# Host layout of x^T and the projection weights: from columns of one wide image to one 512 KB piece per slab

**Profile.** The page is one execution under the profiler, slowest core; times in us unless marked ns, Lnnn a source line. Parts: engine busy times, 40 slices in busy tenths (PEclk is TensorE's granted clock), DMA queues, the critical chain, the costliest instruction groups (busy, mean ns, idle before and its releaser), DMA issues.

```text
span 1491.7 us, 19553 instructions; the slowest of 8 cores (1487.2 to 1491.7 us)
## 1 busy us (share of the span) xinstructions
PE 1463.5 (98%) x6948; PEld 668.7 (45%) x6948; DVE 668.8 (45%) x924; ACT 254.6 (17%) x320; POOL 219.1 (15%) x198
## 2 busy tenths in 40 slices
PE   5999999999999999999999999999999999999997
PEld 2444444444444444444444444444444444444443
DVE  3853445827433544454345435443544354353213
ACT  2322233224211012002200210111011002200210
POOL 2815433742220000000000000000000000000000
PEclk9999999999999999999999999999999999999999
DMA  9967678787995367428642863575276428634511
GB/s 276 302 193 252 212 237 269 226 222 212 297 281 156 85 161 191 135 51 214 180 115 74 231 175 78 139 194 147 64 198 184 115 73 211 167 85 111 154 61 57
DMA packets 140256, 252.96 MB, mean 170 GB/s; under 512 B 75648, under 2 KB 75648, under 8 KB 140160
## 3 DMA queue, kind: packets, MB, share of 16 engines
q1 hardware_dynamic: 135552, 243.31, 58.6%
q10 hardware_dynamic: 4608, 8.39, 1.6%
HBM read 197.13 MB, written 37.75 MB: 157 GB/s over the span
## 4 chain that ended last, share of the span: by engine, by line
PE 96%; DMA 3%; SPq 1%; DVE 0%; issue 0%; POOL 0%; POOLq 0%; DVEq 0%
PE ps L549 43%; PE ps L562 22%; PE ps L473 19%; PE ps L535 7%; PE ps L571 1%; DMA xt_stage<-xt 1%; PE ps L500 1%; PE ps L604 1%; DMA q_fm<-q_ld 1%; DMA wgu<-scr_gu 1%; PE ps L523 0%; SPq L287 0%; SPq L281 0%; DVE outb L796 0%; POOL xT L1053 0%
## 5 line engine op out<-in xcount | busy, mean ns | idle before, releaser
L549 PE MATMUL ps<-ln1T,wgu 128*128 128x512 bf16 x3072 | 664.8, 379 | 3.1 <-DMA wgu<-scr_gu 3.1
L549 PEld LDWEIGHTS ps<-ln1T,wgu 128*128 128x128 bf16 x3072 | 300.4, 98 | 366.2 <-issue 4.5
L562 PE MATMUL ps<-wd_sb,h_fm 128*128 128x512 bf16 x1536 | 335.1, 379 | 0.0
L804 DVE SCALAR_TENSOR_TENSOR h_fm<-ps,silu_b 128x512 bf16<-128x512 f32 x192 | 132.8, 692 | 402.9 <-ACT silu_b L940 402.9
L940 ACT ACTIVATE silu_b<-ps,consts 128x512 bf16<-128x512 f32 x192 | 131.9, 687 | 917.5 <-PE ps L549 917.5
L562 PEld LDWEIGHTS ps<-wd_sb,h_fm 128*128 128x128 bf16 x1536 | 150.3, 98 | 181.2
L1047 POOL TENSOR_TENSOR stats<-stats,consts 128x1 f32<-128x1 f32 x64 | 35.0, 547 | 1047.7 <-DVE stats L771 1047.7
L535 PE MATMUL ps<-a_mat,q_fm 128*128 128x512 bf16 x512 | 114.6, 379 | 0.3 <-issue 0.3
L473 PE MATMUL ps<-wq_sb,xT 128*128 128x512 bf16 x512 | 113.4, 379 | 0.0
L796 DVE SCALAR_TENSOR_TENSOR outb<-ps,ln_bf 128x1024 f32<-128x1024 f32 x32 | 39.2, 1225 | 154.1 <-PE ps L562 154.1
L707 DVE TENSOR_SCALAR texp<-texp 128x1024 bf16<-128x1024 bf16 (+1 forms) x72 | 45.3, 629 | 125.7 <-ACT texp L899 119.8
(11 more groups left out here) (52 smaller groups left out, 641.7 us busy)
## 6 DMA issues: line engine op xcount, KB each, us to landing
wgu<-scr_gu SPq DMA_DIRECT2D x192, 512.0 KB, 4.8
x_f<-x SPq DMA_DIRECT2D x32, 512.0 KB, 6.3
out<-outb SPq DMA_DIRECT2D x32, 512.0 KB, 2.9
wst<-wgi SPq DMA_DIRECT2D x24, 512.0 KB, 7.0
wst<-wui SPq DMA_DIRECT2D x24, 512.0 KB, 7.0
scr_gu<-wbf SPq DMA_DIRECT2D x48, 256.0 KB, 7.1
wst<-wdi SPq DMA_DIRECT2D x24, 512.0 KB, 8.7
xt_stage<-xt SPq DMA_DIRECT2D x18, 512.0 KB, 7.4
```

The source lines that it names most:

```text
L549: mm = e.matmul(out[:, gi * 512:(gi + 1) * 512], wgu[:, m % 4, gi * D + j * 128:gi * D + (j + 1) * 128], ln1T[:, j, :], start=(j == 0), st ...
L562: mm = e.matmul(out[:, hl * 512:(hl + 1) * 512], h_fm[:, m, c * 128:(c + 1) * 128], wd[:, m, hl * 512:(hl + 1) * 512], start=(m == 0), sto ...
L804: e.scalar_tensor_tensor(h_fm[:, m, :], ps[p][:, 512:1024], INV127, silu_b[:, m % 2, :], ALU.mult, ALU.mult).then_inc(pair_free[p], 1)
```

**Timings so far.**

- time, median of 3 runs: 1493.78 us (1492.77 to 1584.26)
- the profiled execution's own time: 1493.23 us
- its span on the slowest core (the 8 cores): 1491.7 us (1487.2 to 1491.7)
- TensorE matmul busy: 1463.5 us, 98% of the span
- VectorE, ScalarE, GpSimd busy: 45%, 17%, 15%
- moved by DMA: 252.96 MB, mean 170 GB/s
- packets: 140256, of them 75648 under 512 B, 140160 under 8 KB

**Computes.**

```python
q = elu(x @ Wq.T) + 1;  k = elu(x @ Wk.T) + 1;  v = x @ Wv.T      # 16 heads of 64
KV = einsum('bshd,bshe->bhde', k, v)
out = einsum('bshd,bhde->bshe', q, KV) / (einsum('bsh d,bhd->bsh', q, k.sum(s)) + 1e-6)
x = layernorm(x + out @ Wo.T)
h = silu(x @ (w_gate/127).T) * (x @ (w_up/127).T)                 # 3072 wide, int32 weights
x = layernorm(x + h @ (w_down/127).T)
```

**Patch.** The host writes x^T as [tile, slab, 128, 1024] and Wk, Wv, Wq, Wo as [slab, 128, 1024]. Before, one slab was a block of 1024 columns out of a row of 4096 (x^T) or 8192 (weights) float32 values: 128 rows of 4 KB, 16 KB or 32 KB apart. Afterwards the same 128 rows of 4 KB follow one another in DRAM. Each slab holds the same values in the same order within a row. The destinations in SBUF, the issue order, the waits and all other engines' programs are the same. The integer weights had one piece per slab already.

```diff
-    xt_hbm = nc.dram_tensor("xt", [NT, 128, NJ * TILE], F32, kind="ExternalInput")
-    w_imgs = {n: nc.dram_tensor(n, [128, NJ * D], F32, kind="ExternalInput")
+    xt_hbm = nc.dram_tensor("xt", [NT, 4, 128, D], F32, kind="ExternalInput")
+    w_imgs = {n: nc.dram_tensor(n, [NJ, 128, D], F32, kind="ExternalInput")
               for n in ("wq", "wk", "wv", "wo")}
...
-                e.dma_start(buf, xt_hbm[t, :, s * D:(s + 1) * D]).then_inc(sem, 16)
+                e.dma_start(buf, xt_hbm[t, s]).then_inc(sem, 16)
...
-                e.dma_start(w_stage[:, n % 8, :], img[:, (n % 8) * D:(n % 8 + 1) * D]
-                            ).then_inc(d_w[n % 8], 16)
+                e.dma_start(w_stage[:, n % 8, :], img[n % 8]).then_inc(d_w[n % 8], 16)
...
-                        e.dma_start(wst[:, r, :], w_imgs["wo"][:, n * D:(n + 1) * D]
-                                    ).then_inc(d_wst[r], 16)
+                        e.dma_start(wst[:, r, :], w_imgs["wo"][n]).then_inc(d_wst[r], 16)
...
-        w_t.reshape(NJ, 128, 2, D // 2).transpose(1, 2, 0, 3).reshape(128, NJ * D))
+        w_t.reshape(4, 2, 128, 2, D // 2).transpose(3, 0, 2, 1, 4).reshape(NJ, 128, D))
...
-        "wo": _w_img(np.ascontiguousarray(Wo.T)),
+        "wo": np.ascontiguousarray(Wo.T.reshape(NJ, 128, D)),
...
-                  xc.reshape(NT, TILE, NJ, 128).transpose(0, 3, 2, 1)
-                  .reshape(NT, 128, NJ * TILE))}
+                  xc.reshape(NT, TILE, 4, 2, 128).transpose(0, 2, 4, 3, 1)
+                  .reshape(NT, 4, 128, D))}
```

More of the change, by code:

```diff
@@ L1105, in build_program @@
     return nc
-def _w_img(w_t):
-    return np.ascontiguousarray(
-        w_t.reshape(NJ, 128, D).transpose(1, 0, 2).reshape(128, NJ * D))
 def _w_img_halves(w_t):
     return np.ascontiguousarray(
-        w_t.reshape(NJ, 128, 2, D // 2).transpose(1, 2, 0, 3).reshape(128, NJ * D))
+        w_t.reshape(4, 2, 128, 2, D // 2).transpose(3, 0, 2, 1, 4).reshape(NJ, 128, D))
 def kernel(L0_attn_x, L0_attn_Wq, L0_attn_Wk, L0_attn_Wv, L0_attn_Wo,
```

**Outcome.** The edit hardly moved the run time (-0.33%).

The kernel took 1488.63 us in the median of 10 runs (1487.12 to 1489.73), before 1494.3 us. The ratio is 0.9967 with a 95% interval of 0.9958 to 0.9975, which is 0.33% or 4.9 us of 1494.3. In some executions one die runs longer at a lower clock; the ratio leaves these out, and so gives 4.9 us where the two medians are 5.7 us apart. It is a small but clear gain, and the time lies inside the predicted range.

The account below looks back on a forecast made before the run. The prediction took matmuls to bound the kernel nearly everywhere, with loads holding TensorE up only at the start. 1493.8 us less 1 us of gain gave about 1492.8 us, range 1487 to 1496 us.

Parts of the forecast that it names:

- Only the start counts: Loads hold TensorE up only at the start; later x^T, Wv, Wq and Wo slabs land while it is busy, gaining nothing.
- The bound on the gain: At the start: even if all 16.4 us of early waits went, the time would be 1477.4 us, 1.1% below before.
- The size: Early loads: almost nothing for one transfer; a tenth of 16.4 us of early waits is 1.6 us, counted as 1 us gain.
- The way to the other side: One-piece slabs crowd the same DRAM parts at the start: a quarter longer adds 6.7 us, 1500.5 us; over 2% slower 0.03.

**Why the prediction was right, and which term was too small.**

The main cause: with rows 16 KB (x^T) or 32 KB (weights) apart in DRAM, the DMA engines needed 204 ns for a packet (mostly one 4 KB row) between 2 and 27 us, and 188 ns with the slabs in one piece, so a core had moved 4.72 MB by 20 us in place of 5.27 MB, and the slabs that TensorE waits for at the start landed later. Its waits for casts of x^T and Wk fell from 15.3 to 11.4 us, as a mean of the cores, and the time from 1494.3 to 1488.63 us (ratio 0.9967, 4.9 us). The particular spacings of 16 and 32 KB cost, not that rows lie apart: with rows lengthened by 4 KB of zeros, which puts them 20 and 36 KB apart, the kernel took 1489.82 us (ratio 0.9966), and with the same zeros behind the rows 1494.95 us (0.9993).

- **Only the start counts** was right: the prediction held that loads after TensorE's first waits buy nothing. With nothing but the first twelve slabs in one piece the whole gain was there (ratio 0.9965), while the later x^T slabs landed as late as before (6.3 us against 6.4 us, mean of the cores' medians between 90 and 290 us). With the change these landed in 5.4 us, and that added nothing.
- **The bound on the gain** was right: no more than the early waits, 16.4 us on the slowest core or 1.1% of the time, could go; 5.1 us of them went.
- **The size was the term that came out wrong.** The prediction expected almost nothing for one transfer, since a spaced x^T slab took 7.1 us to land and a one-piece gate slab 7.3 us; it took a tenth of the early waits, 1.6 us, and counted 1 us of gain on the path. The measured gain is 4.9 us: the waits alone fell by 3.9 us of 15.3, a quarter. The comparison was of two loads that stand at different places in the queue, and the time to landing holds the wait behind other loads: on the same core an x^T slab of the same size and spacing took 17.7 us to land in the first 27 us, with more loads queued. With the change the x^T slab came down by 1.0 us, and the gate slab stayed at 7.0 to 7.1 us. That the time still fell inside the range is owed to the width of the range, which reached 6 us below the sum of 1492.8 us, and not to the sum.
- **What the trace before could show.** Between 2 and 5 us a core moved only 170 GB/s while its engines were busy 81% of the time, 297 ns for one packet, against 184 ns between 27 and 90 us. That row shows a slow start, but not that spacing is to blame, for nearly all loads between 27 and 90 us have the same spacings. With one-piece slabs the two are 200 and 176 ns, and between 5 and 8 us a packet even took longer than before (225 ns against 190). Over 2 to 27 us spacing cost 16 ns a packet, between 27 and 90 us 9 ns. It took the runs with other spacings to tell these apart.
- **The way to the other side**, that one-piece slabs crowd the same parts of DRAM, did not come: between 2 and 20 us a core moves 5.27 MB in place of 4.72 MB.
- **The balance.** As a mean of the cores the span fell by 4.9 us, from 1489.8 to 1484.9. The early waits give 3.9 of it. The 128 matmuls that make K of the first two tiles take 1.5 us less, 30.6 in place of 32.1 us; the prediction had no term for that. The waits for the feed-forward slabs give 0.5 us (1.4 to 0.9), and waits of TensorE for VectorE's work on K and Q take back 1.0 us (0.2 to 1.2). The sum is 4.9 us. The last two terms are not shown to follow from the layout: with the zeros behind the rows, which kept the old spacing and gained nothing, the waits for work on K and Q were 0.8 us too, and with rows 20 and 36 KB apart the waits for feed-forward slabs were 2.0 us and the whole gain was there.

What stays open is why 16 and 32 KB are slow while 4, 20, 36 and 64 KB are not. With rows 64 KB apart the kernel took 1489.49 us, although without a control of the same size. A collision of rows in the same parts of the DRAM would fit all runs, but not as a rule that grows with the power of two, and no run here shows the parts themselves.

**What to carry to other kernels.**

The spacing of rows in DRAM can cost with bytes, packet sizes and engine use unchanged. It shows in what a core has moved by the time that the waiting stage needs its loads (here 4.72 against 5.27 MB between 2 and 20 us), and as more nanoseconds for a packet (busy share x engines x time / packets), not in the median time to landing of loads that queue differently. Where the layout is the host's, lay each slab out in one piece or lengthen the rows by the width of one slab row (4 KB here), and test it on the first loads alone, since loads behind a busy TensorE gave nothing here.

**What the runs showed of the hardware that was not expected.**

The cost is not monotone in the spacing: 16 and 32 KB cost about 4.9 us together, 64 KB nothing that shows in the time (ratio 0.9966; a core moved 5.06 MB between 2 and 20 us, against 4.72 before and 5.27 with one-piece slabs), although every spacing but 20 and 36 KB is a power of two, the 4 KB of the one-piece slabs too.

In the first microseconds not all cores move alike, in either layout. Of each pair of cores (0 and 1, 2 and 3, 4 and 5, 6 and 7) one moved more between 2 and 5 us: 188 to 229 GB/s against 126 to 134 before, and 264 to 296 against 203 to 225 with one-piece slabs. Which core of a pair it is differs between the two executions. Why was not tried.

The first matmuls run at different paces. The groups of the first K stage on core 7, before and after (busy us, mean ns, idle before):

```profile
L571 PE MATMUL ps<-wk_sb,xT 128*128 128x512 bf16 x128 | 31.5, 407 | 16.4 <-DVE wk_sb L699 15.9 <-POOL xT L1053 0.5
```

```profile
L569 PE MATMUL ps<-wk_sb,xT 128*128 128x512 bf16 x128 | 30.3, 396 | 11.9 <-DVE wk_sb L697 11.5 <-POOL xT L1051 0.3
```

The same 128 matmuls are 1.2 us shorter on this core after shorter waits. Its granted clock over the first 26.62 us was 0.95 of full speed before and 1.00 after. On core 1 it was 1.00 over the first 45 us of both kernels, and the matmuls still took 31.1 us in place of 32.9, so the granted clock accounts for a part at most. Groups of eight differ within one execution: before, on core 7, the first eight took 3.57 us and the next eight, below, 1.89 us, with a granted clock of 1.00 in both stretches.

```profile
15.31 1.89 PE L571 MATMUL ps<-wk_sb,xT 128*128 128x512 bf16 x8 [1.53 <-DVE wk_sb L699]
```

What sets their pace was not tried.
